# A mixture-of-experts stage inside a two-layer audio tower: conditional block fetches, loads a unit ahead, and a new order of work

**Trace summary.** One profiled execution on the slowest core, in us unless ns is written; L12 is line 12 of the kernel. 1 busy time (PEld: TensorE's weight loads), 2 busy tenths in 40 slices (PEclk: granted clock), 3 DMA queues, 4 the chain that ended last, 5 costly groups with the idle time before them and its releaser, 6 DMA issues.

```text
span 277.6 us, 3996 instructions
## 1 busy us (share of the span) xinstructions
PE 236.7 (85%) x1423; PEld 152.3 (55%) x1423; DVE 196.0 (71%) x416; ACT 105.3 (38%) x161; POOL 9.1 (3%) x37
## 2 busy tenths in 40 slices
PE   8689879988857696498848549999999999999994
PEld 3445554647521252153323124566489999999983
DVE  1988998797583767927764361787767896797893
ACT  2799470353211121121001002526357572554550
POOL 0510000001000000000000010000100000000000
PEclk9999999999995989869988556999999999999999
DMA  6995999996091999999999339900000000000002
GB/s 219 421 406 213 333 375 395 406 413 236 17 409 43 336 410 402 407 404 400 406 418 423 132 86 419 423 19 0 0 2 0 2 0 0 5 0 2 0 0 76
DMA packets 15653, 60.09 MB, mean 216 GB/s; under 512 B 2065, under 2 KB 2321, under 8 KB 13970
## 3 DMA queue, kind: packets, MB, share of 16 engines
q1 hardware_dynamic: 15474, 59.58, 55.1%
q10 hardware_dynamic: 160, 0.26, 0.2%
HBM read 58.79 MB, written 0.52 MB: 214 GB/s over the span
## 4 chain that ended last, share of the span: by engine, by line
PE 60%; DVE 24%; issue 6%; ACT 6%; DMA 3%; SPq 1%; DVEq 0%; ACTq 0%
PE bank L1159 10%; PE bank L993 8%; PE bank L1059 7%; PE bank L1176 5%; PE bank L970 5%; DMA s_big_raw<-att_w 3%; PE bank L768 3%; PE bank L769 3%; PE bank L770 3%; PE bank L835 3%; PE bank L812 3%; PE bank L898 3%; DVE s_big_raw L1712 2%; PE bank L1096 2%; ACT s_side L522 1%
## 5 line engine op out<-in xcount | busy, mean ns | idle before, releaser
L993 PE MATMUL bank<-s_ring,s_ht 128*32 128x512 f32 x124 | 21.7, 803 | 13.9 <-DVE s_ht L1608 13.8
L1159 PE MATMUL bank<-s_xf_hi,s_f_hi 128*128 128x256 f32 x128 | 31.5, 284 | 0.0
L1159 PE MATMUL bank<-s_xf_hi,s_f_lo 128*128 128x256 f32 x128 | 31.4, 283 | 0.0
L970 PE MATMUL bank<-s_ring,s_xg 128*32 128x384 f32 x248 | 23.7, 508 | 5.4 <-issue 4.5
L1159 PEld LDWEIGHTS bank<-s_xf_hi,s_f_hi 128*128 128x128 f32 x128 | 24.5, 191 | 0.8 <-issue 0.5
L1159 PEld LDWEIGHTS bank<-s_xf_hi,s_f_lo 128*128 128x128 f32 x128 | 24.5, 192 | 0.3
L1615 DVE TENSOR_TENSOR s_y_lo<-bank,s_y_hi 128x512 fp32r<-128x512 f32 x8 | 5.5, 692 | 23.6 <-ACT s_y_hi L612 23.6
L1059 PE MATMUL bank<-s_l_raw,s_xt 128*128 128x512 f32 (+1 forms) x48 | 20.1, 573 | 0.8 <-ACT s_xt L650 0.8
L612 ACT CAST s_y_hi<-bank 128x512 fp32r<-128x512 f32 x8 | 4.7, 586 | 41.4 <-PE bank L993 41.4
L1761 DVE TENSOR_TENSOR s_f_lo<-s_ffn_late,s_f_hi 128x1024 fp32r<-128x1024 f32 x12 | 14.7, 1226 | 5.1 <-ACT s_f_hi L661 5.0
L1176 PE MATMUL bank<-s_xf_lo,s_f_hi 128*128 128x256 f32 x128 | 18.0, 283 | 0.0
(11 more groups left out here) (273 smaller groups left out, 468.8 us busy)
## 6 DMA issues: line engine op xcount, KB each, us to landing
s_ring<-moe_gu SPq DMA_DIRECT2D x31, 768.0 KB, 10.1
s_ring<-moe_dn SPq DMA_DIRECT2D x38, 256.0 KB, 8.7
s_ffn_late<-ffn_w SPq DMA_DIRECT2D x3, 2048.0 KB, 13.7
s_big_raw<-att_w SPq DMA_DIRECT2D x4, 1024.0 KB, 8.6
s_big_raw<-down_w SPq DMA_DIRECT2D x4, 1024.0 KB, 8.0
s_ring<-moe_dn SPq DMA_DIRECT2D x8, 512.0 KB, 12.8
s_l_raw<-l_w SPq DMA_DIRECT2D x1, 2560.0 KB, 14.1
s_ffn_first<-ffn_w SPq DMA_DIRECT2D x1, 2048.0 KB, 18.5
```

What stands on the lines that cost most here:

```text
L970: last = pe.matmul(gu_bank(u)[rows, 0:GU], B["xg"][u // 2 % 2][:, k, at:at + CAP], gu_raw(g)[:, k, :], start=(k == 0), stop=(k == KC - 1))
L993: last = pe.matmul(bank[7][rows, :], B["ht"][:, c, rows], rest_raw(g) if c else dn_raw(g)[:, 0, :], start=(c == 0), stop=(c == 1))
L1159: pe.matmul(tb(j, n)[:, 0:TOK], M[w][j][:, k, n * P:(n + 1) * P], M["xf_hi"][:, k, :], start=(w == "w_hi" and k == 0), stop=False)
```

**Starting point.**

| what | before |
|---|---|
| median of 3 runs | 278.07 us |
| the profiled execution, its own time | 279.35 us |
| its span in the trace | 277.6 us |
| TensorE busy, share of the span | 236.7 us, 85% |
| VectorE busy | 196.0 us, 71% |
| ScalarE busy | 105.3 us, 38% |
| DMA read from HBM | 58.79 MB |
| mean granted clock of TensorE | 0.931 |
| chain that ended last, by engine | PE 60%, DVE 24%, issue 6%, ACT 6%, DMA 3% |

**Computes.**

```python
h = h + _L0_ffn_ref(_layernorm(h), router_w, gate_w, up_w, down_w)
# in _L0_ffn_ref, with 16 experts, F = 192, top 2 of 16 per token:
probs = softmax(x @ router_w)
routing_weights, routing_idx = top_k(probs, 2); routing_weights /= sum
g = einsum('btd,edf->ebtf', x, gate_w);  u = einsum('btd,edf->ebtf', x, up_w)
hid = silu(g) * u
out = einsum('ebtf,efd->ebtd', hid, down_w) combined by routing_weights
h = h + _L1_attn_ref(_layernorm(h), ...)
```

**Change tried.** The transfers of an unused overflow block are not carried out: the program reads the number of used blocks into a register and gives each transfer a condition. The gate and up weights of an overflow block come in three transfers, whose rows are 1 KB, 256 bytes and 256 bytes, so that the columns always lie in the same order; the remainder of the down weights is loaded as 64 rows only. The gate loads of unit u+1 are issued ahead of the down loads of unit u. The gate and up product of 384 columns becomes one of 256 and one of 128 columns, silu and the share product become one instruction each. ScalarE takes over the copy of the transposed hidden rows and the sum of the shares. VectorE's order of work in the units is rewritten. The sum over the tokens begins with the residual rows, by two products with the identity, and the additions of the residual on VectorE go; ScalarE copies the sum back. Four turns of weights of a later stage (`turn(8)` to `turn(11)`) move from the second attention to the end of the units. The diff, cut to its core:

```diff
             def down_of_expert(e):
 
-                if e % 2:
-                    sp.dma_start(dn_raw(e)[:, 0, :], moe_dn[e // 2][:, 1, :]).then_inc(ld_dn[e // 4 % 3], 16)
-                else:
-                    sp.dma_start(dn_raw(e), moe_dn[e // 2][:, 0:3:2, :]).then_inc(ld_dn[e // 4 % 3], 16)
+                own = slice(e % 2 * HALF, (e % 2 + 1) * HALF)
+                sp.dma_start(dn_raw(e)[:, 0, :], moe_dn[e // 2][:, e % 2, :]).then_inc(ld_dn[e // 4 % 3], 16)
+                sp.dma_start(dn_raw(e)[HALF:P, 1, :], moe_dn[e // 2][own, 2, :]).then_inc(ld_dn[e // 4 % 3], 16)
...
-            for u in range(3, UNITS):
-                chosen = {}
+            any_gu = moe_gu.rearrange("e p k n -> (e p) k n")
+            any_dn = moe_dn.rearrange("e p a n -> (e p) a n")
+            held = {}
+
+            def gates_of_unit(u):
+
                 sp.wait_ge(gu_done, u - 2)
                 for g in blocks(u):
-                    if u == STATIC and g == E:
-                        sp.wait_ge(index_ready, 1)
-                    if u >= STATIC:
-                        chosen[g] = sp.value_load(B["xi"][0:1, g - E:g - E + 1], min_val=0, max_val=E - 1)
-                        sp.dma_start(gu_raw(g), moe_gu.rearrange("e p k n -> (e p) k n")[bass.ds(chosen[g] * P, P)]).then_inc(ld_gu[u % 3], 16)
+                    if g < E:
+                        gate_up_part(g)
                     else:
-                        gate_up_part(g)
+                        at = g - E
+                        held[g] = sp.value_load(B["xi"][0:1, at:at + 1], min_val=0, max_val=E - 1)
+                        used, rows, odd = held["count"] > at, bass.ds(held[g] * P, P), held[g] % 2
+                        to = gu_raw(g)
+                        sp.dma_start(to[:, :, 0:2 * P], any_gu[rows, :, 0:2 * P], cond=used).then_inc(ld_gu[u % 3], 16)
+                        sp.dma_start(to[:, :, 2 * P:2 * P + HALF], any_gu[rows, :, bass.ds(odd * -HALF + (GU - HALF), HALF)],
+                                     cond=used).then_inc(ld_gu[u % 3], 16)
+                        sp.dma_start(to[:, :, 2 * P + HALF:GU], any_gu[rows, :, bass.ds(odd * HALF + 2 * P, HALF)],
+                                     cond=used).then_inc(ld_gu[u % 3], 16)
+
+            def downs_of_unit(u):
+
                 sp.wait_ge(dn_done, u - 2)
                 for g in blocks(u):
-                    if u < STATIC:
+                    if g < E:
                         down_of_expert(g)
                     else:
-                        pair = moe_dn.rearrange("e p a n -> (e p) a n")[bass.ds(chosen[g] // 2 * P, P)]
-                        sp.dma_start(dn_raw(g)[:, 0:1, :], pair[:, bass.ds(chosen[g] % 2, 1), :]).then_inc(ld_dn[u % 3], 16)
-                        sp.dma_start(dn_raw(g)[:, 1:2, :], pair[:, 2:3, :]).then_inc(ld_dn[u % 3], 16)
+                        used, odd, pair = held["count"] > g - E, held[g] % 2, held[g] // 2 * P
+                        sp.dma_start(dn_raw(g)[:, 0:1, :], any_dn[bass.ds(pair, P), bass.ds(odd, 1), :], cond=used
+                                     ).then_inc(ld_dn[u % 3], 16)
+                        sp.dma_start(dn_raw(g)[HALF:P, 1:2, :], any_dn[bass.ds(pair + odd * HALF, HALF), 2:3, :], cond=used
+                                     ).then_inc(ld_dn[u % 3], 16)
+
+            gates_of_unit(3)
+            sp.wait_ge(index_ready, 2)
+            held["count"] = sp.value_load(B["xi"][0:1, E - 1:E], min_val=0, max_val=E - 1)
+            for u in range(STATIC, UNITS):
+                gates_of_unit(u)
+                downs_of_unit(u - 1)
+            downs_of_unit(UNITS - 1)
...
             def way_back(u):
 
                 act.wait_ge(back_done, u + 1)
                 if u >= 3:
                     act.wait_ge(added, u - 2)
-                act.activation(B["back"][u % 3][:], bank[6][:, 2 * P:].rearrange("p (t n) -> p t n", t=TILES), ACT.Sign
+                act.activation(B["back"][u % 3][:], share_bank(u).rearrange("p (t n) -> p t n", t=TILES), ACT.Sign
                                ).then_inc(back_ready, 1)
+                if u:
+                    act.wait_ge(share_ready, u)
+                act.activation(B["spare"][:], share_bank(u), ACT.Copy, accum_out=B["share"][:, u:u + 1]).then_inc(share_ready, 1)
+
+            def turned_hidden(u):
+
+                act.wait_ge(ht_done, u + 1)
+                if u:
+                    act.wait_ge(dn_done, u)
+                act.copy(B["ht"][:], bank[6][:, 0:2 * P].rearrange("p (c n) -> p c n", c=2)).then_inc(ht_ready, 1)
 
             def gate_silu(u):
                 act.wait_ge(gu_done, u + 1)
                 if u:
                     act.wait_ge(hm_ready, u)
-                act.activation(B["silu"][:], gu_bank(u)[:].rearrange("p (a n) -> p a n", a=4)[:, 0:3:2, :], ACT.Silu
-                               ).then_inc(silu_done, 1)
+                act.activation(B["silu"][:], gu_bank(u)[:, 0:F], ACT.Silu).then_inc(silu_done, 1)
...
             gathered_out(0)
+            gathered_out(1)
+            gate_silu(0)
             way_back(0)
-            gate_silu(0)
-            gathered_out(1)
             way_back(1)
             for u in range(1, UNITS):
                 gate_silu(u)
+                turned_hidden(u - 1)
                 rows_out_high(u - 1)
                 if u + 1 < UNITS:
                     way_back(u + 1)
@@ -642,7 +665,14 @@
                     selected_later(2 + u // 2)
                 if u in (2, 4):
                     gathered_out(1 + u // 2)
+            turned_hidden(UNITS - 1)
             rows_out_high(UNITS - 1)
...
+            turned_back(8)
+            sum_kept(0)
+            turned_back(9)
             act.wait_ge(moe_done, 1)
+            sum_kept(1)
+            turned_back(10)
...
+            def hidden_columns(ap, main):
+
+                both = ap[:, 0:GU].rearrange("p (a n) -> p a n", a=2)
+                return both[:, :, 0:P] if main else both[:, :, P:F]
+
+            def weight_columns(g, k, main):
+
+                if main:
+                    return gu_raw(g)[:, k, 0:2 * P].rearrange("p (a n) -> p a n", a=2)
+                rest = gu_raw(g)[:, k, 2 * P:GU].rearrange("p (a n) -> p a n", a=2)
+                return rest[:, ::-1, :] if g < E and g % 2 == 0 else rest
+
             def gates_and_ups(u):
 
-                pe.wait_ge(xg_ready, 2 * (u // 2) + 2)
+                pe.wait_ge(xg_first, u // 2 + 1)
+                pe.wait_ge(xg_rest, u // 2 + 1)
                 pe.wait_ge(ld_gu[u % 3], gu_loads(u))
                 if u >= 2:
                     pe.wait_ge(hm_ready, u - 1)
                 if u == 0:
                     pe.wait_ge(ranks_kept, 1)
                 for k in range(KC):
-                    for j, g in enumerate(blocks(u)):
-                        rows = slice(CAP * j, CAP * (j + 1))
-                        at = u % 2 * P + CAP * j
-                        last = pe.matmul(gu_bank(u)[rows, 0:GU], B["xg"][u // 2 % 2][:, k, at:at + CAP], gu_raw(g)[:, k, :],
-                                         start=(k == 0), stop=(k == KC - 1))
+                    for main in (True, False):
+                        for j, g in enumerate(blocks(u)):
+                            rows = slice(CAP * j, CAP * (j + 1))
+                            at = u % 2 * P + CAP * j
+                            last = pe.matmul(hidden_columns(gu_bank(u)[rows], main), B["xg"][u // 2 % 2][:, k, at:at + CAP],
+                                             weight_columns(g, k, main), start=(k == 0 and main), stop=(k == KC - 1 and not main))
                 last.then_inc(gu_done, 1)
...
-                        last = pe.matmul(tb(t, 0)[:], B["back"][u % 3][:, t, :], y[:], start=(u == 0 and part == 0),
+                        last = pe.matmul(tb(t, 0)[:], B["back"][u % 3][:, t, :], y[:], start=False,
...
+            def sum_begun(t):
+
+                pe.matmul(tb(t, 0)[:], ident, h[:, t, :], start=True, stop=False)
+
             pe.wait_ge(h_ready0, TILES)
             scores_of(0)
             pe.wait_ge(su_ready, 1)
             transposes(3, B["xn"], 1)
             pe.wait_ge(turned, 7)
-            keep_warm(bank[7], 4)
+            sum_begun(0)
             scores_of(1)
-            keep_warm(bank[7], 18)
+            sum_begun(1)
+            keep_warm(bank[7], 12)
             rank_sums()
             keep_warm(bank[7], 4)
             gather(0)
+            gather(1)
             gates_and_ups(0)
             shares_turned(0)
-            gather(1)
             shares_turned(1)
             gates_and_ups(1)
...
             hidden_turned(UNITS - 1)
             add_rows(UNITS - 2)
             down_rows(UNITS - 1)
+            turn(8)
             add_rows(UNITS - 1)
+            turn(9)
+            turn(10)
             transposes(4, L["xn"], 0)
+            turn(11)
...
-            def share_of(u):
-
-                dve.wait_ge(back_ready, u + 1)
```

(170 more changed lines are left out.)

37 lines of the change are left out of this document (7 added, 30 removed).

**Effect.** Change in run time: -3.4%.

The changed kernel takes 269.05 us (median of 4 runs) against 278.23 us before; the ratio is 0.966, 95% interval 0.962 to 0.970. It is faster, by 9 us instead of the 24 that were forecast, and outside the range.

A forecast was written before the change was run, and what follows sets the result against it. Weight fetching bound the expert stage before, TensorE and VectorE after. Last gates 17.5 us earlier, 5 us off the tail and 3 to 4 from turns make 26 us, less 2 for short rows: 254 us, range 245 to 267.

The forecast's parts named there:

- tail: From the last unit's gates to 165.09 us: 22.5 us before, with slowed products, fold steps and residual additions; 5 us taken off.
- Bound of the stage before: From about 90 to 153 us the kernel before is bound by fetching weights, with DMA near 410 GB/s without a break.
- eight of them to be used: About eight of fifteen overflow blocks, each about 1.3 MB, are used, leaving some 23 us of transfers instead of 48.
- A unit's step of 8 us: Expert units, gates to gates: 8 us instead of 8.42; six steps put the last gates at 125 us, 17.5 us earlier.
- Two microseconds for the short rows: Overflow block loads: 2 us given back for rows of 256 bytes, which no profile row priced.
- three quarters of a 2.79 us group: In the tail before, products taking 4.21 us for three quarters of a 2.79 us group were read as slowed.
- The turns: Behind the expert stage: turns, one group of which is 2.72 us, go into idle time, gaining 3 to 4 us.
- The strongest way to a slower kernel: Nearly all 15 blocks used, short rows halving the rate: 86 us of transfers instead of 48, ending near 300 us; slower 0.05.

**Why the prediction was wrong in size.**

The direction held, and so did the saving: fewer blocks were fetched, and the engines could step as fast as forecast. One term of the sum was far too small, and the engine that became the next bound had no term. Below, "stage" is the time from the first gates to the first transposes of the next layer, in the profiled execution of each kernel; it was 93.09 us before and 83.32 after.

**The main cause of the outcome.** The kernel became 9.2 us faster because eight of the 15 overflow blocks are no longer fetched: with all 15 fetched, in the changed kernel's way, it took 282.8 us, 13.8 us more. It gained no more than that because each used block's gate and up weights come as three transfers with rows of 1 KB, 256 and 256 bytes. With one transfer of 6 KB rows in their place the same kernel took 253.2 us, 15.8 less, and its stage 65.95 us, 17.4 less. That this comes so close to the 254 us of the forecast is partly luck: its tail was 2.3 us better than forecast, and its unit 1 began 4.8 us later than before, for which the forecast had no term. How much the new order of the engines' work brings by itself was not tried.

**Bound of the stage before: borne out by the trace.** The kernel before fetched 15 blocks at about 400 GB/s without a break, and its last unit waited for them; no run changed the fetching alone there, and TensorE also waited for VectorE's copy. The forecast took eight of them to be used; the issues show seven (of the twelve gate issues of unit 5 the last three, those of its fourth block, are short: 0.16 us instead of 0.54). The transfers moved 48.72 MB instead of 60.09. The page's "HBM read" cannot be used for this: it is 56.82 MB in the changed kernel and also where all 15 blocks are fetched, so it counts what was issued, not what was done.

**A unit's step of 8 us: right for the engines, wrong for the kernel.** The forecast took TensorE and VectorE for the next bound and 8 us for a step from one unit's gates to the next's. In the changed kernel the six steps from unit 1 to unit 7 take 64.7 us (77.79 to 142.53), 10.8 each, so the last unit starts when it did before. With one transfer they take 47.5 us (82.00 to 129.45), 7.9 each. VectorE's copy, for which TensorE waited 13.8 us in the kernel before, is off the path (0.5 us for ScalarE's).

**Two microseconds for the short rows: the step that failed.** "I give back 2 us for the short rows of 256 bytes", which the forecast priced from no row, should have been some 17, in two nearly equal parts. With three transfers a block whose rows are 1.5 to 3 KB on all partitions, the kernel took 260.2 us and its stage 74.10: the 9.2 us up to there belong to the cut along the columns, that is, to short pieces and to the register work for their addresses. Pieces of 512 bytes in a single transfer cost 6.5 us of stage by themselves. From 74.10 to the 65.95 us of the one transfer it is 8.2 us: the two further transfers of each used block, and with them the two idle ones of each unused block. The two parts are not wholly separate, since short pieces also hold SP: four issues took 11.35 us with 512-byte pieces and 4.66 with whole rows.

**What the forecast had no term for: SP as the engine that ends last.** In the kernel before, SP waits for slots to come free. In the changed one it waits for no engine from 81.55 to 149.56 us; it works through 45 gate and 30 down transfers of overflow blocks, with what their conditions need, and the eight down loads of unit 3. A condition saves the transfer and not the issue: a used block's gates cost SP about 3.3 us, an unused one's 2.1. Leaving the issues for units 6 and 7 out of the program, with not a byte less moved, brought 4.4 us (264.7 us), and 7.0 in the stage. Idle issues alone, two a block beside the one transfer, cost 2.2 us (255.4 us), 1.8 in the stage, with less register work than in the changed kernel; against the 8.2 us above, this speaks for the real ones counting more, but does not settle it. How far SP's own instructions and how far a full queue, which no view shows, make a real issue dear was not separated.

**The tail: better than forecast.** From the last gates to the transposes it is 15.25 us instead of 22.5, 7.2 us gained where 5 were taken. TensorE waits 0.43 and 1.07 us there, where it had waited 0.43, 2.60, 0.79 and 3.68 us before, and its products run at the higher of the two clock levels (granted clock 1.00 instead of 0.68). The last unit's three blocks take as long as four do (2.80 against 2.81 us), so its 4.21 us before probably held less slowing than "three quarters of a 2.79 us group" suggests. How much the dropped residual additions, the moved fold steps and ScalarE's copy each gave was not tried.

**The turns: nearly the number, for another reason.** The layers behind the experts take 2.9 us less, where 3 to 4 were taken for the turns moved into idle time. But where six products of turns stood before, TensorE now waits 1.63 and 0.41 us for VectorE, and that stretch is only 0.2 us shorter (188.07 to 194.51 us before, 178.03 to 184.28 after). What came is chiefly the clock: the layer's first sixteen products take 5.40 instead of 7.43 us, at a granted clock of 1.00 (157.7 to 166 us) instead of 0.69 (165 to 175 us). TensorE's timeline, first of the kernel before and then of the changed one:

```profile
167.03 7.43 PE L1059 MATMUL bank<-s_l_raw,s_xt 128*128 128x512 f32 x16 [0.82 <-ACT s_xt L650]
```

```profile
159.20 5.40 PE L1118 MATMUL bank<-s_l_raw,s_xt 128*128 128x512 f32 x16
```

**One loss not seen ahead.** The first gates start 2.46 us later than before. The gather starts 1.55 us later (70.47 instead of 68.92 us), and the rest is the gather of the second half, which now stands ahead of them; at the gates of unit 1 only 0.60 us are left. Ahead of the gather TensorE waits 2.45 us for the last part of the down weights of the feed-forward block, a wait that the kernel before did not have. Its issue moved from 43.62 to 45.83 us, as the eight loads of experts' down weights ahead of it became sixteen. In the other kernels built on the change this wait is between 2.1 and 5.7 us; putting the issue first, which would test this cause, was not tried.

**The strongest way to a slower kernel** named ahead, that nearly all blocks are used and short rows halve the rate, was partly there: the rate fell from 398 (92 to 138 us before) to 266 GB/s (83 to 115 us after), but with seven blocks and not fifteen. With fifteen it did end slower, at 282.8 us and not near 300: the rate there was 262 GB/s (88 to 140 us), about two thirds and not half.

**What to carry to other kernels.**

A condition on a transfer saves its bytes, not its place in the issuing engine's stream: count issues, register loads and conditions as work of that engine, and ask whether its stream fits into the time that the others now need. Before splitting a transfer to get the data into a more convenient order, price both the pieces and the issues; here the order of columns that made one silu and one product out of several instructions cost 15.8 us in SP's stream and the transfers. When the bytes go, look which engine has no waits left: it is the next bound.

**What the runs showed of the hardware.**

- Pieces of 512 bytes on all 128 partitions moved at 295 GB/s, rows of 6 KB at 414, rows of 1.5 and 3 KB at 400, from the same memory on the same queue. The Trainium skill, "DMA: Bandwidth & Descriptors", section "Specifications", puts the smallest transfer for the full rate at 512 bytes. The trace differs from that figure: at 512 bytes nearly three tenths of the rate were gone, and the measurement decides.
- Transfers to 64 and 32 partitions with 6 KB rows moved at 221 GB/s, about half of the 414 on all 128. The Trainium skill, "SBUF — State Buffer", section "Door 1: The DMA port swizzle", says that partitions 0 to 63 reach only 8 of the 16 ports and gives about 218 GB/s for them; the trace agrees, with 221.
- A transfer whose condition is false still takes its place: 0.12 to 0.16 us for the issue itself and, with its register operations, 2.12 us for the three of a block.
- Waiting is paid twice on TensorE: the granted clock in the expert stage was 0.83 before, 0.90 after, and 0.97 with one transfer, where TensorE was busy 60.2 us for the same products that took 65.8 us in the changed kernel. The gates of a unit took 2.81 us at the higher of the two levels (granted clock 1.00 from 91 to 95 us), and 4.2 to 4.7 us in three of the units for whose loads TensorE had waited.
